# A vision-transformer tower layer in f32 on one core: setup, Gram stage, head weights, last gates, first search and MLP start rearranged

## What was changed

It has six parts.

- **Setup.** bq lies in two more columns of Wq's tile (`wq_b`), so that L159's product has 258 columns and L171 is gone. ACT's queue issues the five bias columns, each kind with a semaphore of its own; x is loaded ahead of Wv and Wo. POOL makes `bq_rows` and `bv_rows`. The bk product goes ahead of the Wv Wo product, and the two value-bias products (`value_bias`) move into the first project chunk, behind its key projection. DVE makes `x_lo` ahead of `a_lo`. gamma, beta, attn_bo, prelu, bo_col and wr are loaded by SP behind the first four gate loads.
- **Gram stage.** Of the two symmetric blocks half of high x high and high x low is computed; the transpose is added in the head weights. ACT makes four copies of 128x1024 a chunk (two of them times 0.5) for one of 128x2048, DVE two differences for one, PE per 128 tokens 4 matmuls of 512 columns and 6 of 256.
- **Head weights and first chunk.** Six products for four, 24 column sums for 16. Then the values and gates of the first chunk's second half, in other banks, ahead of the softmax's end. POOL's tables come after the Gram stage's last chunk and not after the softmax. The MLP's weights are loaded after the sixth product for the fourth.
- **Last gates.** In DVE's last step the low part of the gated values comes ahead of the moments.
- **Search.** For item 0 a multiplication of 128x512 goes from DVE to ACT, and `top_in_lane` is made in two halves, each followed by its half of L1361.
- **MLP.** In the first layer's group the products with the high part come first, and only the last two of a unit's first group wait for the low part.

```diff
-            for t, name, sem in ((wqT, "tok_WqT", qk_loaded), (wkT, "tok_WkT", qk_loaded),
-                                 (wvT, "tok_WvT", vo_loaded), (wo, "tok_Wo", vo_loaded)):
-                sp.dma_start(t[:, :, :], ins[name].rearrange("(k p) n -> p k n", p=P)).then_inc(sem, 16)
+            for t, name in ((wq_b[:, :, 0:D], "tok_WqT"), (wkT[:, :, :], "tok_WkT")):
...
+            pool.wait_ge(bq_ld, 32)
+            pool.wait_ge(bv_ld, 16)
+            for k in range(KD):
+                nc.gpsimd.tensor_scalar(bq_rows[:, k, :], ones[:, :], wq_b[:, k, D:D + 1], None, ALU.mult).then_inc(rows, 1)
+                nc.gpsimd.tensor_scalar(bv_rows[:, k, :], ones[:, :], bv1[:, k, 0:1], None, ALU.mult).then_inc(rows, 1)
...
-            dve.wait_ge(loaded, 16 * n_loads)
-            dve.wait_ge(made, 3)
-
-            for k in range(KD):
-                nc.vector.tensor_scalar(bq_rows[:, k, :], ones[:, :], bq2[:, k, 0:1], None,
-                                        ALU.mult).then_inc(rows, 1)
...
+                for t, name, sem in ((wq_b[:, :, D], "tok_bq", bq_ld), (wq_b[:, :, D + 1], "tok_bq", bq_ld),
+                                     (bk2[:, :, 0], "tok_bk", bk_ld), (bk2[:, :, 1], "tok_bk", bk_ld),
+                                     (bv1[:, :, 0], "tok_bv", bv_ld)):
+                    act.dma_start(t, ins[name].rearrange("(k p) -> p k", p=P)).then_inc(sem, 16)
...
+            pe.wait_ge(bq_ld, 32)
             for j in range(KD):
                 for k in range(KD):
-                    mm = pe.matmul(pa[j][:, 0:D], wkT[:, k, j * P:(j + 1) * P], wqT[:, k, :], start=k == 0,
+                    mm = pe.matmul(pa[j][:, 0:D + 2], wkT[:, k, j * P:(j + 1) * P], wq_b[:, k, :], start=k == 0,
                                    stop=k == KD - 1)
                 mm.then_inc(prod, 1)
+            pe.wait_ge(bk_ld, 32)
+            for j in range(KD):
+                for k in range(KD):
+                    mm = pe.matmul(pb[:, 2 * j:2 * j + 2], wq_b[:, k, j * P:(j + 1) * P], bk2[:, k, :],
+                                   start=j == 0 and k == 0, stop=k == KD - 1, skip_group_check=True)
+            mm.then_inc(prod, 1)
...
+        def value_bias(pe):
             pe.wait_ge(rows, 2 * KD)
-            for j in range(KD):
-                cols = slice(j * P, (j + 1) * P)
-                for k in range(KD):
-                    pe.matmul(pv[j][:, D:D + 2], wkT[:, k, cols], bq2[:, k, :], start=False,
-                              stop=k == KD - 1, skip_group_check=True)
-                for k in range(KD):
-                    pe.matmul(pb[:, 2 * j:2 * j + 2], wqT[:, k, cols], bk2[:, k, :], start=j == 0 and k == 0,
-                              stop=k == KD - 1, skip_group_check=True)
             for k in range(KD):
-                pe.matmul(pr_[:, 0:D], bv_rows[:, k, :], wo[:, k, :], start=k == 0, stop=k == KD - 1,
-                          skip_group_check=True)
+                pe.matmul(pr_[:, 0:D], bv_rows[:, k, :], wo[:, k, :], start=k == 0, stop=k == KD - 1, skip_group_check=True)
...
+                    if early(c, 1) and b == 0:
+                        for n, name in (("gamma", "attn_gamma"), ("beta", "attn_beta"), ("attn_bo", "attn_bo"),
+                                        ("prelu", "tok_prelu_a")):
+                            sp.dma_start(W[n][:, :], ins[name].partition_broadcast(P)).then_inc(pr.sem("w_rows_ld"), 16)
...
+                past(sp, g_hi_ok, c * 4 - 4)
...
-                nc.scalar.activation(g_hi[:, h], g32[:, h], ACT.Copy).then_inc(g_hi_ok, 1)
+                for tile, s, half in ((g_own, 0, 1.0), (g_other, 1, 1.0), (g_other, 0, 0.5), (g_own, 1, 0.5)):
+                    nc.scalar.activation(tile[:, h, s], g32[:, h, s], ACT.Copy, scale=half).then_inc(g_hi_ok, 1)
...
-                dve.wait_ge(g_hi_ok, c + 1)
-                nc.vector.tensor_tensor(g_lo[:, h], g32[:, h], g_hi[:, h].bitcast(F32), ALU.subtract).then_inc(g_lo_ok, 1)
+                for s, tile in enumerate((g_own, g_other)):
+                    dve.wait_ge(g_hi_ok, c * 4 + s + 1)
+                    low = nc.vector.tensor_tensor(g_lo[:, h, s], g32[:, h, s], tile[:, h, s].bitcast(F32), ALU.subtract)
+                low.then_inc(g_lo_ok, 1)
...
+                        if b == 0:
+                            value_bias(pe)
...
-                        s, m = i // 2, i % 2
-                        if early(c, 1) and j == 0 and i == 2:
+                    tile = slice(j * D, (j + 1) * D)
+                    for m in range(KD):
+                        cols = slice(j * D + m * P, j * D + (m + 1) * P)
+                        first = early(c, 1) and j == 0
+                        high, low = g_own[:, h, 0, cols], g_lo[:, h, 0, cols]
+                        pe.matmul(G[m][:, 0:2 * D], high, g_other[:, h, :, tile], start=first, stop=False, skip_group_check=True)
+                        pe.matmul(G[m][:, 0:2 * D], high, g_lo[:, h, :, tile], start=False, stop=False, skip_group_check=True)
+                        pe.matmul(G[m][:, D:2 * D], low, g_other[:, h, 1, tile], start=False, stop=False, skip_group_check=True)
+                    for m in range(KD):
+                        if early(c, 1) and j == 0 and m == 0:
                             pe.wait_ge(y_evac, END * 2)
-                        cols = slice(j * D + m * P, j * D + (m + 1) * P)
-                        tile = slice(j * D, (j + 1) * D)
-                        out = G[i][:, 0:2 * D] if s == 0 else G[i][:, 0:D]
-                        for n, (w, x) in enumerate(split_products(
-                                g_hi[:, h, s, cols], g_lo[:, h, s, cols],
-                                g_hi[:, h, s:2, tile], g_lo[:, h, s:2, tile])):
-                            mm = pe.matmul(out, w, x, start=early(c, 1) and j == 0 and n == 0,
-                                           stop=False, skip_group_check=True)
+                        high = g_other[:, h, 1, j * D + m * P:j * D + (m + 1) * P]
+                        pe.matmul(G[2 + m][:, 0:D], high, g_own[:, h, 1, tile], start=first, stop=False, skip_group_check=True)
+                        mm = pe.matmul(G[2 + m][:, 0:D], high, g_lo[:, h, 1, tile], start=False, stop=False, skip_group_check=True)
...
+    return (M["V_first"], M["GB_first"]) if (c, j) == (0, 1) else (M["V"], M["GB"])
...
+        if (c, j) == (0, 1) and w == "g" and b == 1:
+            pe.wait_ge(pr.sem("hw_step"), 1)
...
-        for i, (g0, c0, w) in enumerate(((0, 0, wk), (0, D, wq), (0, D, wk), (2, 0, wk))):
-            if i == 3:
-                pe.wait_ge(prod_ok, 1)
+        for i, (g0, c0, w) in enumerate(((0, 0, wk), (0, 0, wq), (0, D, wq), (0, D, wk), (2, 0, wk), (2, 0, wq))):
+            if i >= 3:
+                pe.wait_ge(prod_ok, i - 2)
...
+        values_and_gates(pr, pe, W2, M, 0, 0, 1)
...
             def step(c, h):
+                if c == NC:
+                    low(c - 1, 1 - h, 1)
                 if within(c, 2) and c - 2 < NC - 1:
                     moments(c - 2, h, 1)
-                if within(c, 1):
+                if within(c, 1) and c < NC:
                     low(c - 1, 1 - h, 1)
                 if within(c):
...
-            pool.wait_ge(pr.sem("hw_step"), 8)
             for n in ("st_mn", "st_mnT"):
                 pool.wait_ge(pr.sem(n), (32 if n == "st_mnT" else 16) * pr.B * NC)
+            pool.wait_ge(pr.sem("g_done"), NC)
             made = pr.sem("mw_made")
-            nc.gpsimd.memset(power[:, :], -0.5).then_inc(power_ok, 1)
...
+                    if c == 1:
+                        pe.wait_ge(o_ok, 2)
+                        values_and_gates(pr, pe, W2, M, c, h, 0, (1, 2))
+                    else:
+                        pe.wait_ge(o_ok, c * 4)
+                        values_and_gates(pr, pe, W2, M, c, h, 0, (c * 4 - 1, c * 4))
...
+    def act_rows(self):
+
+        nc, Q = self.pr.nc, self.Q
+        nc.scalar.wait_ge(self.tiled, 1)
+        nc.scalar.activation(self.numbers[:, Q:2 * Q, :], self.in_tile[:, :, :], ACT.Copy,
+                             scale=self.W3["row"][:, 0:1]).then_inc(self.row_ok, 1)
 
     def dve_lanes(self):
 
-        self.pr.nc.vector.tensor_tensor(self.in_lane[:, :, :], self.lane_b[:, :].unsqueeze(1).to_broadcast([P, P, self.pr.ST]),
-                                        self.W3["lanes"][:, :, :], ALU.is_equal).then_inc(self.counted, 1)
+        half = self.pr.ST // 2
+        for i in range(2):
+            few = slice(i * half, (i + 1) * half)
+            self.pr.nc.vector.tensor_tensor(self.in_lane[:, :, few], self.lane_b[:, few].unsqueeze(1).to_broadcast([P, P, half]),
+                                            self.W3["lanes"][:, :, few], ALU.is_equal).then_inc(self.counted, 1)
...
-                pe.wait_ge(lo_ok, (u + 1) * KD)
+                pe.wait_ge(hi_ok, (u + 1) * KD)
                 for j in range(FT):
                     past(pe, gelu_ok, u * FT + j if u * FT + j > 1 else 0)
```

(20 more changed lines are left out.)

129 lines of the change are left out of this document (71 added, 58 removed).

## The program it belongs to

```python
# tokenizer, for both batch items
q, k, v = x @ Wq + bq, x @ Wk + bk, x @ Wv + bv
y = einsum('bts,bsd->btd', d_gamma * (q @ k.T), v) @ Wo + bo
h = where(y >= 0, y, prelu_a * y)
# attention over the batch items, on m = layernorm(h); N = 2, L = 4096
mn = layernorm(m) * gamma + beta
q, k, v = mn @ Wq, mn @ Wk, mn @ Wv
g = sigmoid(mn @ Wg + bg)
att = softmax(einsum('slhc,tlhc->sth', q, k) * scale, axis=1)    # 2 x 2 x 8 numbers
h = h + (einsum('sth,tlhc->slhc', att, v) * g) @ Wo + bo
# MLP on the 2047 tokens with the largest router weights, on x = layernorm(h)
weights = x @ wr + br
sel_idx = top_k(weights, 2048)[1][:, :2047]
y = (gelu(x[sel_idx] @ w1 + b1) @ w2 + b2) * weights[sel_idx]
h = h + x; h[sel_idx] += y
```

## The kernel as it stood

| | |
|---|---|
| three runs | 2057.74, 2058.73, 2061.10 us (median 2058.73) |
| the profiled execution's own time | 2060.18 us |
| its span in the trace | 2058.50 us |
| mean granted clock of TensorE | 0.981 of full speed |
| PE busy | 1986.8 us (97%) |
| PE weight loads | 1644.2 us (80%) |
| DVE busy | 1219.7 us (59%) |
| ACT busy | 675.1 us (33%) |
| POOL busy | 453.7 us (22%) |
| DMA | 250.14 MB, mean 122 GB/s |

### One profiled run, no edit

How to read it: one execution, slowest core, us unless ns; L and a number is a source line. 1 busy time by engine, 2 the same in 40 slices (tenths; PEclk the granted TensorE clock), 3 DMA queues, 4 the chain that set the end, 5 groups by cost and what they waited for, 6 DMA issues and landing times.

```text
span 2058.5 us, 27479 instructions
## 1 busy us (share of the span) xinstructions
PE 1986.8 (97%) x9534; PEld 1644.2 (80%) x9534; DVE 1219.7 (59%) x2220; ACT 675.1 (33%) x1094; POOL 453.7 (22%) x578
## 2 busy tenths in 40 slices
PE   7999999999999999999999999999999989939998
PEld 6888888888888888888888878888887878828897
DVE  4646565655656566766565656556565348866553
ACT  4422222222222225422222222222222237625554
POOL 3302020202102022321020202112021247623442
PEclk8999999999999999999999999999999989969999
DMA  4232433333243333232433333342434449712110
GB/s 144 82 110 69 162 122 123 113 122 121 93 163 108 128 113 133 82 120 96 164 103 133 113 123 102 122 153 83 143 112 142 170 174 312 272 60 59 42 42 32
DMA packets 88114, 250.14 MB, mean 122 GB/s; under 512 B 11968, under 2 KB 32448, under 8 KB 88000
## 3 DMA queue, kind: packets, MB, share of 16 engines
q1 hardware_dynamic: 84928, 240.27, 34.9%
q0 software_dynamic: 3072, 8.44, 1.3%
HBM read 194.05 MB, written 54.62 MB: 121 GB/s over the span
## 4 chain that ended last, share of the span: by engine, by line
PE 90%; DVE 4%; issue 2%; ACT 2%; POOL 1%; DMA 0%; SPq 0%; DVEq 0%; ACTq 0%; POOLq 0%
PE bank L663 35%; PE bank L678 34%; PE bank L1581 4%; PE bank L810 4%; PE bank L1602 4%; PE bank L713 3%; PE bank L1174 2%; PE bank L635 1%; PE bank L609 1%; PE bank L619 1%; DVE kt L482 0%; DVE vf L493 0%; PE bank L648 0%; ACT work L380 0%; PE bank L836 0%
## 5 line engine op out<-in xcount | busy, mean ns | idle before, releaser
L678 PE MATMUL bank<-x_hi,kt 128*128 128x512 f32 x2048 | 724.2, 396 | 1.5 <-DVE work L519 1.4
L519 DVE SCALAR_TENSOR_TENSOR work<-bank,d_col,gate 128x512 f32<-128x512 f32 x512 | 384.0, 750 | 554.0 <-PE bank L678 544.9
L398 ACT ACTIVATE p_hi<-work 128x512 fp32r<-128x512 f32 x512 | 324.1, 633 | 1066.0 <-PE bank L663 1023.0
L678 PEld LDWEIGHTS bank<-x_hi,kt 128*128 128x128 f32 x2048 | 384.3, 188 | 90.8 <-DVE work L519 2.6
L663 PE MATMUL bank<-p_hi,v_hi 128*128 128x512 f32 x1024 | 407.1, 398 | 0.3 <-ACT yT L360 0.2
L663 PE MATMUL bank<-p_hi,v_lo 128*128 128x512 f32 x1024 | 404.0, 394 | 0.0
L663 PE MATMUL bank<-p_lo,v_hi 128*128 128x512 f32 x1024 | 403.4, 394 | 0.0
L678 PE MATMUL bank<-x_lo,kt 128*128 128x512 f32 x1024 | 401.1, 392 | 0.0
L507 DVE TENSOR_TENSOR p_lo<-work,p_hi 128x512 fp32r<-128x512 f32 x512 | 367.6, 718 | 29.2 <-ACT p_hi L398 29.1
L568 POOL TENSOR_SCALAR spread<-mv 128x4 f32<-128x4 f32 x16 | 4.9, 308 | 1125.8 <-DVE mv L451 1125.8
L663 PEld LDWEIGHTS bank<-p_hi,v_hi 128*128 128x128 f32 x1024 | 192.2, 188 | 50.7 <-DVE p_lo L507 5.3
(11 more groups left out here) (227 smaller groups left out, 2275.2 us busy)
## 6 DMA issues: line engine op xcount, KB each, us to landing
gate<-in_gateT SPq DMA_DIRECT2D x256, 512.0 KB, 3.6
work<-in_xT SPq DMA_DIRECT2D x32, 512.0 KB, 4.6
scratch_rows<-rows SPq DMA_DIRECT2D x16, 518.0 KB, 3.7
scratch_h<-work SPq DMA_DIRECT2D x16, 512.0 KB, 3.0
scratch_mn<-mn_sb SPq DMA_DIRECT2D x16, 512.0 KB, 6.7
scratch_mT_hi<-mT_hi SPq DMA_DIRECT2D x16, 512.0 KB, 2.7
scratch_mT_lo<-mT_lo SPq DMA_DIRECT2D x16, 512.0 KB, 4.0
gate<-scratch_mn SPq DMA_DIRECT2D x16, 512.0 KB, 4.3
```

The costliest lines, as they stand in the source:

```text
L398: nc.scalar.activation(p_hi[:, i % 2, :], p32[:, i % RP, :], ACT.Copy).then_inc(hi_done, 1)
L519: nc.vector.scalar_tensor_tensor(p32[:, i % RP, :], S[i % 2][:, :], d_col[:, i:i + 1], gate[:, g % RG, j, :], ALU.add, ALU.mult).then_inc( ...
L678: mm = pe.matmul(S[i % 2][:, :], w, x, start=n == 1, stop=n == 3 * KD)
```

## Forecast, written ahead of the run

PE was taken to bound the kernel, with 90% of the chain of waits. Setup -8.1, Gram -13.7, head -2.0, last gates +0.2, search -1.5, MLP -1.0 make -26.1; 2060.18 becomes 2034.1, less 1.45: 2032.6 us, range 2027.5 to 2037.5.

## Measured

The edit saved 1.3% of the run time.

The changed kernel takes 2032.01 us (median of four runs, 2031.73 to 2032.68), the kernel before 2058.99 (median of four, 2057.74 to 2061.10). The ratio is 0.987 with a 95% interval of 0.9858 to 0.9882. The forecast was 2032.6. The profiled execution took 2031.88, with a span of 2030.2 us: 28.3 less than the span of before, where the sum said 26.1.

What follows compares the result with a forecast made beforehand.

Steps and rivals of the forecast that it cites:

- the 0.3 of the copies: Ahead of the first Gram chunk: ACT's copies take 3.9 with DVE hidden between, -0.3 us.
- The high clock from the projections on: Setup: projections and value bias at PE's high clock, first values copy at 20.1; all at the low clock 24.3.
- Rival 1: Setup: late bias columns or a low clock, -3.9 for -8.1, total 2036.8 us; chance 0.20.
- Rival 4: All goes well: early columns, clock high beside softmax, 1.4 and 2.5 more gained, 2028.7 us; chance 0.16.
- the new wait: Gram stage, ahead of the second chunk: behind DVE's rectify and moments, the wait grows from 0.49 to 2.2 us.
- the chain over POOL: Head stage: softmax, sigmoid, POOL, low part reach the projection at 1684.1, PE's own work at 1684.2.
- rival 2: Head stage gives its gain back: low clock throughout or m late, +1.0 for -2.0, 2035.6 us; chance 0.13.
- the prediction's own signs of being wrong: Projection start after 17, a Gram chunk above 6.9, or PE waiting for m or MLP raw weights in first chunks.
- the term for the next chunk's loads: Head stage: loads issued 3.6 later; their being late was only the bad end, +1.0 for -2.0.
- Rival 3: Search: the one-hot's two halves run at the single rate, +0.7 for -1.5, 2034.8 us; chance 0.05.
- The 1.45 that I took off: Whole kernel: the profiled execution before took 2060.18, 1.45 above its three-run median, so 1.45 was subtracted from the sum.

Runs made afterwards that it cites:

- e11: Changed kernel with both the search and the MLP's first layer as in the kernel before; span 2032.2 us (changed kernel 2030.2).
- e3: Changed kernel with one more ACT copy of 4096 numbers a chunk in the Gram stage; span 2037.5 us (changed kernel 2030.2).
- e1: Changed kernel with the five bias columns issued by SP behind the weights and x, none by ACT; time 2033.22 us, span 2031.5.
- e4: Changed kernel with the first chunk's second-half values and gates back in the mix, waiting for the first half's additions; span 2035.9 us (changed kernel 2030.2).
- e2: Changed kernel with the low x other product widened from 256 to 512 columns in 64 matmuls; Gram stage 62.93 us for 56.38, span 2035.0.
- e12: Changed kernel plus product sums on DVE, early m loads, second Gram chunk's low parts earlier, softmax as sigmoid; 2025.01 us, 0.9843 of the kernel before.
- e5: Changed kernel with POOL's tables behind the softmax again; Gram's end to first projection 40.03 us for 37.03, span 2033.1.
- e10: Changed kernel with DVE's last step in the old order, moments then the low part; span 2032.4 us (changed kernel 2030.2).
- e9: Kernel before, unchanged, profiled a second time; 2055.62 us, span 2053.9 (first profile 2058.5), MLP's first matmul to end 206.20 for 207.6.

## Afterwards

### Why the prediction was right

**The setup.** The end is right within 0.2 at the first Gram matmul (-8.18 for -8.1 and the 0.3 of the copies), but not by its parts. The first product waited for the columns until 6.24 (5.9 forecast). The bk product took 1.6 and Wv Wo 3.1 by the starts (2.0 and 2.6 forecast), so the projections began at 14.48 for 14.3. The first values copy came at 20.69 for 20.1; as much came back before the Gram stage, 0.24 of it in the shorter wait ahead of its first matmul, and no run shows where the rest did. The high clock from the projections on, which I chose, held: they start every 0.23. Ahead of them it was low: the trace's records of the granted clock begin at 14.4 us in this profile, and PE's matmuls ahead of that take twice the time of those behind it. In seven other profiles of the same setup they begin at 9.7 to 11.0, the pair of products took 2.5 to 2.9 for 4.7, and the projections began 1.5 to 2.2 earlier. In e11:

```profile
9.81 1.03 PE L163 MATMUL bank<-bk,wq_b 128*128 128x2 f32 x8
10.69 1.97 PE L169 MATMUL bank<-wo,wvT 128*128 128x256 f32 x8
12.33 0.57 PE L646 MATMUL bank<-x_hi,a_hi 128*128 128x512 f32 x1
```

Over all profiles the first Gram matmul came at 1566.1 to 1569.0 with this setup (e3 and e1 aside) and at 1574.35 and 1576.42 without it, so the gain is 5.3 to 10.3, and to have come within 0.2 of one pair of profiles is partly luck. Rival 1's mechanism showed in part (the clock low until 14.4), but not its price: the latest first values copy with this setup is 21.32 (e4) against its 24.3. Rival 4's 18.7 was nearly reached in those seven (18.43 to 19.15), but by the clock. Its early columns appear nowhere: the first product started at 5.96 to 6.83 in every profile with the columns on ACT's queue. Of the setup's edits only the columns' queue was undone by itself (e1). That the bias rows no longer hold PE up is read from the trace, where PE stands nowhere between 6.24 and the values.

For the late weight there is the rule of the Trainium skill (DMA: Bandwidth & Descriptors, queues, rings and completion order) that two queues share the 16 engines in turns. The traces agree: with the columns on ACT's queue wkT took 4.5, with them behind the weights (e1 and before) 3.1.

**The Gram stage.** -13.52 for -13.4, with both of its halves: the saving per chunk (a steady chunk 8.40 before, 6.53 after: 1.87 for 1.86), and the new wait of 1.99 (2.2 forecast) behind the moments. e2 shows that beside this wait PE's columns bound the stage, e3 that ACT's copies do not, and e12 that the wait can go. One size was off: a steady chunk takes 6.53 (copies start every 6.53), not 6.7. And one thing was missing: in six of the eight other profiles in which this stage is as in the changed kernel, the clock fell behind that wait and the stage took 57.93 to 57.97 instead of 56.4, a gain of 11.9. The forecast hit the rarer case of these nine profiles.

**The head stage.** -2.65 for -2.0; against the second profile of before it is -1.72. The bound was named rightly: PE's own work, with the chain over POOL close behind (e5 shows 1.4 of slack; the forecast had 0.1). Three sizes were off and cancelled in part. The 24 two-column products took 5.42, not 8.0, since the clock stayed high until they were done; it fell behind them, so that the second half's values and gates took 8.6, not 7.5. In four other profiles (e1, e2, e3, e10) the clock fell sooner, the products took 6.4 to 6.7 and the values and gates 7.4 to 7.6, and the stretch was still 36.9 to 37.1: the low stretch cost the same wherever it fell. And m was late by 0.65, rival 2's mechanism at about a fifth of its 3.0. PE waiting for m was one of the prediction's own signs of being wrong. It appeared, because the term for the next chunk's loads was put at nothing.

**Last gates, search, MLP.** -0.15 for +0.2, -1.48 for -1.5, -1.04 for -1.0. The first of these is smaller than its stretch varies (8.64 to 9.42). Rival 3 (single rate of the cut one-hot) is out: 2.36 for two halves, against 4.5 by that rival. The Trainium skill (VectorE: DVE Perf Modes, what auto-detection actually checks), which kept the double rate for 16-bit tensors with step 1, agrees.

**The total.** The profiled execution came to 2031.88 where the sum said 2034.1, and the median to 2032.01 where 2032.6 was forecast. So the closeness of the second pair is partly chance. 1.3 of the 2.2 is the clock in the MLP of the first profile of before (e9), 0.65 the head stage, 0.35 the last gates; the setup and the Gram stage together take 0.1 back. The 1.45 that I took off stood for such disturbances of that execution; the changed kernel's own profiled execution lay at its median, so the two errors of about 2 and 1.5 nearly cancel.

### What to carry to other kernels

Where one engine fills the path, cost each stretch by that engine's own instructions, then look for the one place where the shortened work now waits for something queued behind unrelated work: here 2 us behind the moments, which a reordering of one other engine took away. Two edits can both be needed for one gain (undoing either of e4's and e5's gave 3 back), so undo each alone; undoing both at once, which was not done here, would tell what they are worth together. A difference of a few tenths of a per cent between two single profiles should be shown on a second profile of the same kernel before it is explained.
